# Order of VectorE's two hidden-layer operations in the experts, and the place and time at which the second local layer's tables are made

**Profile.** How to read it: one execution, slowest core, us unless ns; L and a number is a source line. 1 busy time by engine, 2 the same in 40 slices (tenths; PEclk the granted TensorE clock), 3 DMA queues, 4 the chain that set the end, 5 groups by cost and what they waited for, 6 DMA issues and landing times.

```text
span 2761.7 us, 40185 instructions
## 1 busy us (share of the span) xinstructions
PE 2447.1 (89%) x14958; PEld 1128.4 (41%) x14958; DVE 2049.9 (74%) x3139; ACT 1435.3 (52%) x2501; POOL 1053.9 (38%) x664
## 2 busy tenths in 40 slices
PE   6799995898877986798679999999999999999897
PEld 4433432544334664466423333333343333333344
DVE  7887776516979975997578888788878888788542
ACT  5565552535646762677235555455545555445462
POOL 1011110402745542554105555455545555455530
PEclk9899997899989998999889999999999999999999
DMA  5000000101000000000000000000000000000000
GB/s 207 0 1 1 1 1 0 55 1 42 1 16 1 1 1 1 1 2 1 26 32 5 9 9 9 9 9 6 8 9 9 9 9 9 9 5 9 9 1 16
DMA packets 20831, 37.92 MB, mean 14 GB/s; under 512 B 10462, under 2 KB 12638, under 8 KB 19612
## 3 DMA queue, kind: packets, MB, share of 16 engines
q1 hardware_dynamic: 20636, 35.35, 3.7%
HBM read 32.99 MB, written 2.35 MB: 13 GB/s over the span
## 4 chain that ended last, share of the span: by engine, by line
PE 53%; DVE 31%; issue 9%; ACT 6%; POOL 1%; DMA 0%; DVEq 0%; ACTq 0%; POOLq 0%; SPq 0%
PE PS L2617 13%; PE PS L2608 12%; PE PS L1237 6%; DVE NR L2821 5%; PE PS L2578 5%; DVE WK L847 3%; DVE W L2839 2%; DVE NR L272 2%; DVE WK L2163 2%; PE PS L1219 2%; ACT WK L790 2%; DVE WK L2139 1%; DVE WK L269 1%; PE PS L2564 1%; DVE WK L2146 1%
## 5 line engine op out<-in xcount | busy, mean ns | idle before, releaser
L2821 DVE TENSOR_REDUCE NR<-PS 128x2 f32<-128x1024 f32 x512 | 626.1, 1223 | 208.6 <-PE PS L2579 208.5
L2717 ACT ACTIVATE WK<-PS 128x1024 f32<-128x1024 f32 x512 | 496.7, 1022 | 487.0 <-PE PS L2608 409.2
L2892 POOL TENSOR_TENSOR W<-W,WK 128x1024 f32<-128x1024 f32 x224 | 527.2, 2353 | 475.2 <-DVE W L2839 406.7
L2617 PE MATMUL PS<-WK,W 128*64 128x512 f32 x2048 | 494.1, 603 | 0.0
L2608 PE MATMUL PS<-WK 64*128 64x512 f16 (+1 forms) x4096 | 484.0, 376 | 0.0
L2839 DVE TENSOR_TENSOR W<-W,WK 128x1024 f32<-128x1024 f32 x224 | 284.8, 1272 | 14.7 <-ACT WK L2717 14.6
L2608 PEld LDWEIGHTS PS<-WK 64*128 64x128 f16 (+1 forms) x4096 | 198.9, 94 | 219.3 <-ACT WK L2717 6.5
L2617 PEld LDWEIGHTS PS<-WK,W 128*64 128x64 f32 x2048 | 124.1, 136 | 249.3 <-issue 173.6
L2578 PE MATMUL PS<-WK 64*128 64x512 f16 x512 | 196.2, 383 | 31.2 <-DVE NR L2821 29.6
L2579 PE MATMUL PS<-WK 64*128 64x512 f16 x512 | 196.2, 383 | 0.0
L2178 POOL TENSOR_TENSOR WK<-WK,W 128x512 f32<-128x512 f32 x64 | 113.3, 1792 | 172.7 <-DVE WK L2123 93.8
(11 more groups left out here) (368 smaller groups left out, 4279.6 us busy)
## 6 DMA issues: line engine op xcount, KB each, us to landing
XB<-l_rdens SPq DMA_DIRECT2D x62, 128.0 KB, 2.9
W<-in_mw SPq DMA_DIRECT2D x8, 512.0 KB, 12.2
W<-in_l2w SPq DMA_DIRECT2D x1, 3114.0 KB, 12.0
W<-in_f1w SPq DMA_DIRECT2D x1, 2816.0 KB, 19.2
W<-in_l3w SPq DMA_DIRECT2D x1, 2816.0 KB, 9.5
W<-in_f3w SPq DMA_DIRECT2D x1, 2816.0 KB, 9.8
W<-in_mw SPq DMA_DIRECT2D x8, 256.0 KB, 12.2
CBB<-in_cbb SPq DMA_DIRECT2D x1, 1360.0 KB, 8.4
```

The lines of the kernel that those rows point to most:

```text
L2617: m = e.matmul(k.PS[64 * i:64 * i + 64, 4, :], self.V[:, kt, g, :], self.PTB[kt // 2 % 2][:, kt % 2, i, :], start=kt == 0, stop=kt == NT - 1)
L2717: e.activation(self.PTB[kt // 2 % 2][:, kt % 2, :, :], self.k.PS[:, 2 * (kt % 2):2 * (kt % 2) + 2, :], ACT.Exp, scale=1.0 / 64).then_inc(s ...
L2821: e.tensor_reduce(self.PM[ji % 2][:, u // 4, :, u % 4], self.k.PS[:, 6:8, :], AX.X, ALU.max).then_inc(self.maxes.sem)
L2892: e.tensor_tensor(ac, ac, p, ALU.add).then_inc(self.acc1.sem)
```

**Starting point.**

| | before |
|---|---|
| time, median of three runs | 2767.54 us (2764.68 to 2770.51) |
| profiled execution, its own time | 2763.47 us |
| its span in the trace | 2761.7 us |
| granted TensorE clock, mean | 0.958 |
| TensorE busy | 2447.1 us, 89% |
| VectorE busy | 2049.9 us, 74% |
| ScalarE busy | 1435.3 us, 52% |
| GpSimd busy | 1053.9 us, 38% |

**Computes.**

```python
# block 0, feed-forward: 8 experts, the best two of each token are kept
def _expert_ffn(xf, wa, ba, wb, bb):
    h = xf @ wa.T + ba
    h1, h2 = jnp.split(h, 2, axis=-1)
    h = jax.nn.silu(h1) * h2
    return h @ wb.T + bb
outs = jax.vmap(_expert_ffn, in_axes=(None, 0, 0, 0, 0))(xf, w1, b1, w2, b2)
...
# block 2, attention part: selective scan over 128 channels x 16 states
def step(h, inp):
    d_t, u_t, B_t, C_t = inp
    dA = jnp.exp(d_t[..., None] * A)
    h = dA * h + (d_t * u_t)[..., None] * B_t[:, None, :]
    y = jnp.einsum('bdn,bn->bd', h, C_t)
    return (h, y)
...
# block 2, feed-forward part: two local layers; qs, ksc are each layer's own scales
q = l2norm(q) * qs
k = l2norm(k) * ksc
q = q * cos * scale + rotate_half(q) * sin * scale
k = k * cos / scale + rotate_half(k) * sin / scale
o = local_attention(q, k, v)
x = x + o @ wo
h = shift_token(x)
mu = h.mean(-1, keepdims=True)
var = h.var(-1, keepdims=True)
h = (h - mu) / jnp.sqrt(var + 1e-05) * lg + lb
h = h @ w1 + b1
a, g = jnp.split(h, 2, axis=-1)
x = x + (a * jax.nn.gelu(g, approximate=False)) @ w2 + b2
```

**Patch.** In the experts, VectorE's two operations on the hidden layer swap places within an iteration: it multiplies the features of job i - 1 and then takes the low part of job i - 2; before, it took the low part first. Nothing else of the experts changes.

The second local layer's tables are made in units 0 to 15 of the scan, one step in each, stored to DRAM (2 MB) by one DMA, and fetched back by one DMA when the first local feed-forward has begun. The first layer's tables, which use the same place, are made in units 19 to 31 (16 steps over 13 units), after the store. GpSimd's 16 steps at the end of the first local feed-forward are gone. A wait of GpSimd on its own earlier results moves from units 8 and 10 to the end of 7 and 9.

```diff
--- before
+++ after
@@ -162,16 +162,18 @@
         e.wait_ge(*after_l1.end(4))
         e.dma_start(self.k.W2[:, 0:1024], self.k.A["cw"].broadcast_to([P, 1024])).then_inc(self.cw.sem, 16)
 
-    def sp_later(self, e, after_moe, after_f1, mamba_rows, kept, ff1, after_ff1):
+    def sp_later(self, e, after_moe, after_f1, tables, mamba_rows, kept, ff0, ff1, after_ff1):
 
         k, A = self.k, self.k.A
         e.wait_ge(*after_moe.end(4))
         e.dma_start(k.W0[:, 0:6228], A["l2w"]).then_inc(self.l2w.sem, 16)
         e.wait_ge(*after_f1.end(4))
         e.dma_start(k.W1[:, :], A["l3w"]).then_inc(self.l3w.sem, 16)
+        tables.sp_store(e)
         mamba_rows(e, 3)
         e.dma_start(k.x_keep, k.X[:, :, :].rearrange("p t f -> p (t f)")).then_inc(kept.sem, 16)
         e.wait_ge(*kept(16))
+        tables.sp_fetch(e, ff0.begin)
         e.wait_ge(*ff1.begin.end(4))
         e.dma_start(ff1.X5, k.x_keep).then_inc(ff1.kept.sem, 16)
         if after_ff1:
@@ -834,17 +836,17 @@
         w_low(1, 3)
         e.wait_ge(*self.bias(1))
         for i in range(128 + 5):
-            if 2 <= i < 130:
-                j = i - 2
-                hb = self.HP[j % 4]
-                e.wait_ge(*self.hh(j + 1))
-                e.scalar_tensor_tensor(out=hb[:, 1, :], in0=self.S1[j % 4], scalar=0.125, in1=hb[:, 0, :], op0=ALU.mult, op1=ALU.subtract).then_inc(self.hl.sem)
             if 1 <= i < 129:
                 j = i - 1
                 b, x, kb = self.job(j)
                 e.wait_ge(*self.up(2 * j + 2))
                 e.wait_ge(*self.silu(j + 1))
                 e.scalar_tensor_tensor(out=self.S1[j % 4], in0=k.bank(2 + j % 3), scalar=self.MB1[:, x * 8 + 4 + kb:x * 8 + 5 + kb], in1=self.S1[j % 4], op0=ALU.add, op1=ALU.mult).then_inc(self.hid.sem)
+            if 2 <= i < 130:
+                j = i - 2
+                hb = self.HP[j % 4]
+                e.wait_ge(*self.hh(j + 1))
+                e.scalar_tensor_tensor(out=hb[:, 1, :], in0=self.S1[j % 4], scalar=0.125, in1=hb[:, 0, :], op0=ALU.mult, op1=ALU.subtract).then_inc(self.hl.sem)
             n = i + 3 + self.AHEAD
             if 1 <= i and n < 32:
                 w_low(n // 4, n % 4)
@@ -1763,8 +1765,6 @@
         for u in range(self.UNITS):
             h = self.H[u % 3]
             e.wait_ge(*self.scan(u + 1))
-            if u in (8, 10):
-                e.wait_ge(*self.least(u // 2 - 1))
             if u < 16:
                 e.tensor_copy(self.state[:, u:u + 1], h[:, 1023:1024]).then_inc(self.kept.sem)
             for b in range(2):
@@ -1780,11 +1780,17 @@
                 self.delta(e, u - 9)
             elif u in (13, 14):
                 self.delta_u(e, u - 11)
-            elif u >= 16:
-                self.tables.pool(e, 0, u - 16)
+            if u in (7, 9):
+                e.wait_ge(*self.least(3 + (u - 7) // 2))
+            if u < 16:
+                self.tables.pool(e, 1, u)
+            elif u >= 19:
+                for n in range((u - 19) * 16 // 13, (u - 18) * 16 // 13):
+                    self.tables.pool(e, 0, n)
 
 
 class LocalTables:
+
 
 
 
@@ -1793,8 +1799,28 @@
     def __init__(self, k, ld):
         self.k, self.ld = k, ld
         tiles = lambda ap: ap.rearrange("p (t s d) -> p t s d", t=NT, s=2)
+        self.both = k.W0[:, 7252:11348]
         self.CT, self.SN = tiles(k.W0[:, 7252:9300]), tiles(k.W0[:, 9300:11348])
-        self.made = k.counter("la_tables", 2 * self.STEPS)
+        self.second = k.nc.dram_tensor("la_second_tables", (P, 4096), F32, kind="Internal").ap()
+        self.made = [k.counter("la_tables%d" % l, self.STEPS) for l in range(2)]
+        self.stored = k.counter("la_tables_stored", 16)
+        self.fetched = k.counter("la_tables_fetched", 16)
+
+    def ready(self, e, l):
+
+        if l:
+            e.wait_ge(*self.fetched(16))
+        else:
+            e.wait_ge(*self.made[0](self.STEPS))
+
+    def sp_store(self, e):
+        e.wait_ge(*self.made[1](self.STEPS))
+        e.dma_start(self.second, self.both).then_inc(self.stored.sem, 16)
+
+    def sp_fetch(self, e, after_first):
+        e.wait_ge(*self.stored(16))
+        e.wait_ge(*after_first.end(4))
+        e.dma_start(self.both, self.second).then_inc(self.fetched.sem, 16)
 
     def pool(self, e, l, n):
 
@@ -1802,13 +1828,15 @@
         tab = k.W1[:, 2560:5632].rearrange("p (s c t d) -> p s c t d", s=2, c=3, t=NT)
         a, oh = l * 128 + s * 64 + hf * 32, 1 - hf
         scale = k.c("qks", a, a + 32).unsqueeze(1).broadcast_to([P, 8, 32])
-        if not n:
+        if not n and l:
             e.wait_ge(*self.ld.l3w(16))
+        elif not n:
+            e.wait_ge(*self.stored(16))
         if sines:
             i = e.tensor_tensor(self.SN[:, ts_, s, oh * 32:oh * 32 + 32], tab[:, s, 2 if oh == 0 else 1, ts_, :], scale, ALU.mult)
         else:
             i = e.tensor_tensor(self.CT[:, ts_, s, hf * 32:hf * 32 + 32], tab[:, s, 0, ts_, :], scale, ALU.mult)
-        i.then_inc(self.made.sem)
+        i.then_inc(self.made[l].sem)
 
 
 class LocalAttention:
@@ -2099,7 +2127,7 @@
         self.xt.dve(e)
         e.memset(self.PT[0:64, :, 128:192], 0.0).then_inc(self.zero.sem)
         e.memset(k.XT[64:128, 0:1], 0.0).then_inc(self.zero.sem)
-        e.wait_ge(*self.tables.made(16 * self.l + 16))
+        self.tables.ready(e, self.l)
         if self.kept:
             e.wait_ge(*self.kept(16))
         for i in range(NT + 5):
@@ -2190,8 +2218,8 @@
 
 
 
-    def __init__(self, k, ld, l, tables=None, const=None):
-        self.k, self.ld, self.l, self.tables, self.const, self.begin = k, ld, l, tables, const, Barrier(k)
+    def __init__(self, k, ld, l, const=None):
+        self.k, self.ld, self.l, self.const, self.begin = k, ld, l, const, Barrier(k)
         wk, o0 = k.wk, l * 3114
         self.w1 = k.W0[:, o0 + 2048:o0 + 2730]
         self.w2 = k.W0[:, o0 + 2730:o0 + 3114].rearrange("p (k f) -> p k f", k=3)
@@ -2341,9 +2369,6 @@
             e.wait_ge(*self.summed(1))
         row = k.c("fb2", self.l * 128, (self.l + 1) * 128)
         e.tensor_tensor(k.X[:, :, :], k.X[:, :, :], row.unsqueeze(1).broadcast_to([P, NT, P]), ALU.add).then_inc(self.biased.sem)
-        if self.tables:
-            for n in range(self.tables.STEPS):
-                self.tables.pool(e, 1, n)
 
 
 class LastConstants:
@@ -2919,10 +2944,10 @@
             k.retire(ended)
         la0 = LocalAttention(k, ld, 0, tables, mamba.ln)
         k.retire("mb_")
-        ff0 = LocalFeedForward(k, ld, 0, tables)
+        ff0 = LocalFeedForward(k, ld, 0)
         la1 = LocalAttention(k, ld, 1, tables)
         const = LastConstants(k, ld)
-        ff1 = LocalFeedForward(k, ld, 1, None, const)
+        ff1 = LocalFeedForward(k, ld, 1, const)
         l3 = Attention(k, ld, const, ff1.ln)
         f3 = Ternary(k, k.W0[:, 6228:11860], k.W0[:, 0:5644], ld.f3w, "f3", l3.ln)
         stages = (l0, moe, l1, f1, mamba, la0, ff0, la1, ff1, l3, f3)
@@ -2939,7 +2964,7 @@
             if UPTO > 4:
                 ld.sp_taps(e, f1.begin)
             if UPTO > 5:
-                ld.sp_later(e, after_moe, after_f1, mamba.ln.rows, la0.kept, ff1, l3.begin if UPTO > 6 else None)
+                ld.sp_later(e, after_moe, after_f1, tables, mamba.ln.rows, la0.kept, ff0, ff1, l3.begin if UPTO > 6 else None)
             if UPTO > 6:
                 l3.sp(e)
             stages[-1].ln.rows(e, 3)
```

**Forecast.** No engine is full in the experts; the VectorE-ScalarE ring bounds them, with TensorE the next limit. The sum was 2767.5 - 28 - 5.7 + 2 = 2736; the forecast was 2737 us, between 2727 and 2750.

**Outcome.** The kernel now needs 1.6% less time.

The changed kernel takes 2724.38 us (2719.90 to 2725.49) against 2769.03 us (2764.68 to 2772.59) for the kernel before beside it: a ratio of 0.9836 with a 95% interval of 0.9818 to 0.9855, that is 44.7 us faster. The forecast was 2737 us, between 2727 and 2750: the direction was right, the gain too small, and the time lies 2.6 us under the range.

A forecast was written before the change was run, and what follows sets the result against it.

The forecast's parts named there:

- 28 us from the experts: Experts: swapping VectorE's product and low part fills its wait for ScalarE, saving 28 us after 33 us was reduced.
- 5.7 us from the first local feed-forward: First local feed-forward: without GpSimd's table steps beside them, twelve VectorE steps give back 12 x 0.47 = 5.7 us.
- 2 us lost in the scan: Scan: table steps of 0.70 us in its units make GpSimd late at unit 16, costing about 2 us.
- the next limit: Experts after the swap: TensorE's nine matmuls cost about 1.94 us, with gate spreading and row sums 2.1 us a job.
- 5 us off for the first 25 jobs: Experts: 33 us lowered to 28 us because early jobs also split weights and pipeline ends cost a little.
- VectorE's wait for ScalarE: Experts: VectorE stands still 64.4 us before the low part while ScalarE writes the high part; the swap fills this.
- the ring of VectorE and ScalarE: Experts: product (744 ns), ScalarE's high part (629 ns) and low part (886 ns) follow in turn, 2.36 us a job.
- the forecast's mechanism: Experts: the swap puts the next product into VectorE's wait, opening the ring until TensorE limits, 0.26 us a job.
- twelve steps of 0.65 us: First local feed-forward: VectorE's reciprocal root steps on the path to the matmuls, up to 0.646 us against a median 0.176 us.
- a wait of VectorE for GpSimd at the scan's unit 16: Scan: GpSimd, with table steps and other work in units 7 to 14, arrives late; about 2 us lost.
- The rival of the forecast: Experts and scan: TensorE already paces the experts and all 16 table steps delay the scan, 2773 us; chance of slower 0.02.

**Why the forecast was right in direction and too small.**

The forecast had three terms: 28 us from the experts, 5.7 us from the first local feed-forward, and 2 us lost in the scan, 31.7 us in all. Measured were 44.7 us. The main cause of the outcome is the swap of VectorE's two operations in the experts: by itself it made the kernel 39.3 us faster (ratio 0.9862, 0.9843 to 0.9881), and the experts' stretch from the first to the last product fell from 301.8 us to 264.4 us. The tables by themselves gave 5.6 us (0.9978, 0.9969 to 0.9988). The two add up to 44.9 us.

- **That fails: 28 us from the experts.** The forecast took the experts' 2.36 us a job, had TensorE as the next limit at 2.1 us, and got 0.26 us x 128 = 33 us; then it took 5 us off for the first 25 jobs, in which VectorE also splits weights, and for the ends of the pipeline. The limit was right: with eight instead of nine matmuls a job, the changed kernel's stretch fell by a further 21.5 us. But the term was too small: measured are 36.0 us in the changed kernel and 37.4 us with the swap alone. Both of its steps did that. The mean of 2.36 us hid two speeds: 2.17 us in the first 25 jobs and 2.43 us in the others, and after, 2.00 us and 2.12 us. So the first 25 gained 0.17 us each and the others 0.31 us, not 0.26 us. And the 5 us had no row for their size: that the early jobs gain less is true, but against 0.26 us each it takes off only 2.1 us.
- **Incomplete: why the old order was slow.** The forecast named VectorE's wait for ScalarE (64.4 us) and took 886 ns as the low part's length. That was a mean of two: 0.69 us mostly, and about 1.80 us in 23 jobs, where GpSimd's sum started just ahead of it (0.01 us in most). Where nothing collided, a job of the old order took 2.11 us, close to what the ring of VectorE and ScalarE takes for one job, product, high part and low part one after the other (0.74 + 0.63 + 0.69 = 2.06 us); a job with a collision took 3.22 us. With the old order and GpSimd's sums cut to 8 of 512 columns, the wait for ScalarE stayed (65.1 us), no low part was longer than 0.74 us, and the experts took 23.6 us less. In a closed ring, whatever lengthens one link lengthens the job. So 23.6 us, most of the swap's 37.4 us, go away without any swap once the sums are out of the way; only the other 13.8 us, mostly jobs of 1.94 us instead of 2.11 us, are what the forecast's mechanism by itself explains. That 28 us came as near as they did owes something to luck: the mean that the forecast started from held the collisions, of which it did not know. The long low parts did not vanish with the swap (15.2 us are still lost in them, 24.8 us before), but there no cost of them shows: in the changed kernel with more work for GpSimd ahead of each sum, 11 us of them were gone, and the stretch was 266.6 us against 265.8 us. Whether the new order would also bear them at their full length stays open: that run and one with the gate moved between product and low part were meant to bring them back, and made GpSimd wait instead.
- **Right: the first local feed-forward.** 5.7 us were forecast, from twelve steps of 0.65 us that should fall to 0.176 us. They fell to 0.17 us, and the stage is 6.4 us shorter with the tables alone than with the swap alone (20.3 us against 26.7 us from bias to output matmul).
- **Right in kind, too large: the scan.** 2 us were forecast for the table steps beside it, as a wait of VectorE for GpSimd at the scan's unit 16. The two traces seemed to show 4.3 us (123.0 and 127.3 us), but with the tables left where they were and only the swap made, the scan took 126.6 us too. The steps themselves cost 0.6 to 0.7 us, at the place that was named: that wait is 1.0 us with the tables alone and 0.3 us with the swap alone. The other 3.7 us go along with TensorE's granted clock: 0.91 over the scan's first 20 us in the one trace of before, 0.83 in the others, and later, where most of it is lost, 0.50 for 3.4 us where before has 1.00. That the clock is the whole cause is not shown, and what made it differ was not tried.
- **The rival of the forecast**, that TensorE already paced the experts and the kernel would end at 2773 us, is refuted by the same 37.4 us and by the scan's 0.6 to 0.7 us.

The Trainium skill, "SBUF — State Buffer", section "Who interferes with whom", states that a VectorE instruction with two SBUF inputs contends with a GpSimd instruction that reads SBUF, that one with at most one SBUF input (outside certain fast modes) does not, and that the order of issue decides which of the two waits. The traces agree: the low part has both inputs in SBUF and took 1.80 us beside the sum, against 0.69 us; the product, with one input in PSUM, took 0.75 us beside the sum in the changed kernel, and at most 753 ns in all 128 jobs; and where the low part started first, it was the sum that took 1.58 us instead of 1.26 us.

**What to carry to other kernels.**

When two engines hand work to and fro with no slack, look at the longest, not only the mean, of each operation in the ring: a mean far above the median (886 against 692 ns) can be a second cost, here worth 23.6 us; once another engine set the pace, losses of the same kind showed no cost. Look for different speeds of the jobs, from start to start, before multiplying a mean saving, and take nothing off that no row shows. And a difference between two single traces in one stage (4.3 us in the scan) needs a run with that part undone before it is put down to the change: here 0.6 to 0.7 us of it was.

**What the runs showed of the hardware that was not expected.**

- Who waits turns on a few tenths of a microsecond: the low part that started 0.01 us behind GpSimd's sum took 1.80 us; the one that started 0.23 us ahead of it kept 0.68 us, and the sum took 1.58 us.
- Giving GpSimd a second operation of 256 columns ahead of each sum shortened VectorE's low parts, from a mean of 800 ns to 714 ns: more work on GpSimd, but the low part now mostly got in ahead of the sum, whose median rose from 1.27 us to 1.75 us.
- Beside back-to-back table steps of 0.70 us, VectorE's steps on 16 columns, 0.17 us alone, took 0.65 us each: tiny operations went at the pace of GpSimd's long ones.
